# Value groups in two column halves, a lag of 29 slots, and a reordered prologue in a fused attention and expert layer

## The diff under test

The lag goes from 27 to 29 slots, and the "max" jobs move one slot later. Value groups of the two rotary phases are issued as two column halves, the first two slots ahead of the second; so are groups from slot 256 on, except the last. In the prologue the rotary k products no longer wait for `wx`; the copy of `wx` into `wv_sb` moves behind the statistics of batch 1 and has a semaphore of its own. GpSimd makes two of the residual steps of the first k. The rows of k that hold ones are now written by an extra product, so that two ScalarE copies of whole banks replace two of 48 rows by 1,024 columns. Batch 1 is normalised on VectorE after the first q, no longer on GpSimd. The q products of batch 1 move from slots 8 and 10 to 22 and 24, its value products from 22 and 25 to 9 and 29.

```diff
-SHIFT_LAG = 27
+SHIFT_LAG = 29
...
+def value_steps(quad, tile):
+    at = value_slot(quad, tile)
+    if quad < B * QUADS:
+        return [(at - 2, quad, tile, slice(0, S // 2)), (at, quad, tile, slice(S // 2, S))]
+    if at >= ALL_UNITS and (quad, tile) != (PHASES * QUADS - 1, NT - 1):
+        return [(at, quad, tile, slice(0, S // 2)), (at + 2, quad, tile, slice(S // 2, S))]
+    return [(at, quad, tile, slice(0, S))]
...
-            (8, "q_rope", 1), (10, "q_swap", 1), (22, "v0", 1), (25, "v1", 1)]
+            (9, "v0", 1), (22, "q_rope", 1), (24, "q_swap", 1), (29, "v1", 1)]
...
-    jobs += [(QUNITS * n + 19, "max", n) for n in range(PHASES * QUADS)]
+    jobs += [(QUNITS * n + 20, "max", n) for n in range(PHASES * QUADS)]
...
+            by_pool = b > 0 or w == "k"
-            (dve if b == 0 else pool).append((steps[2], f"rest_{w}", r))
+            (pool if by_pool else dve).append((steps[2], f"rest_{w}", r))
...
-            (dve if b == 0 else pool).append((steps[4], f"lo_{w}", r))
+            (pool if by_pool else dve).append((steps[4], f"lo_{w}", r))
...
+    pool.append((-8, "blanks", 0))
...
                 for j in range(QUAD):
-                    mm = pe.matmul(o_ps[32 * j:32 * j + 32, :],
+                    mm = pe.matmul(o_ps[32 * j:32 * j + 32, part],
                                    vt[p][:, tile, QUAD * gh + j, 16 * w:16 * w + 32],
-                                   weights[:, QUAD * (quad % 2) + j, tile, :],
+                                   weights[:, QUAD * (quad % 2) + j, tile, part],
...
-                    pe.wait_ge(wx_landed, 16)
-                    if name[0] == "k" and name != "k_plain":
+                    if name in ("k_rope", "k_swap"):
                         taken(pe, "merge", 0)
+                    else:
+                        pe.wait_ge(wx_landed, 16)
...
+                        if which == 1 and part == 0:
+                            pe.matmul(to[:, slot, :], ones_place, kt[0][:, 0, :], start=True, stop=False)
...
-                        for ab in range(2):
-                            rows = slice(HALF * ab, HALF * ab + HROWS)
-                            act.activation(kt[0][rows, 0:FIRST_SLOTS, :], score_ps[rows, 0:FIRST_SLOTS, :],
-                                           ACT.Copy).then_inc(first_taken, 1)
+                        for at in range(FIRST_SLOTS):
+                            act.activation(kt[0][:, at, :], score_ps[:, at, :], ACT.Copy).then_inc(first_taken, 1)
...
-                dve.wait_ge(wx_landed, 16)
-                dve.tensor_copy(wv_sb[:, PLAIN, :], wx_sb[:, 4, :])
...
                 moments_of(1)
+                dve.wait_ge(wx_landed, 16)
+                dve.tensor_copy(wv_sb[:, PLAIN, :], wx_sb[:, 4, :]).then_inc(wv_made, 1)
...
                         dve.tensor_copy(qt[0][:, k, :], shift_ps[:, k, :]).then_inc(first_taken, 1)
+                        spread_of_x(1)
...
                 blank_rows(kt[0], 1.0)
+                blank_values(phase(ROPE, 0))
                 spread(0)
                 pool.wait_ge(xn_done[0], NT)
                 for which in (1, 0):
                     make_places(which)
+                spread(1)
                 blank_rows(qt[0], 0.0)
```

More of the change, by code:

```diff
@@ L205, in at_slot @@
 def at_slot(table, slot):
-    return [(name, k) for at, name, k in table if at == slot]
+    return [entry[1:] for entry in table if entry[0] == slot]
 def need(eng, semaphore, value):
@@ L271, in layer_kernel @@
         places = [of.rearrange("p (k s c) -> p k s c", k=3, s=FIRST_SLOTS) for of in places_bf]
+        ones_f32 = weights[:, 2 * QUAD - 1, 2, 0:64]
+        ones_place = ones_f32.bitcast(BF16)
         negmax = sb("negmax", [128, 2, NT, 2, 2])
@@ L320, in layer_kernel @@
         wx_landed = sem("wx_landed")
+        wv_made = sem("wv_made")
         factors_landed = sem("factors_landed")
@@ L564, in shift, with value @@
                           qt[p % 2][row:row + ROWS, i // 2, :], start=True, stop=True).then_inc(shifted, 1)
-            def value(quad, tile):
+            def value(quad, tile, part):
                 p, gh, w = quad // QUADS, quad % QUADS // 2, quad % 2
@@ L571, in value @@
                     pe.wait_ge(clipped, NT * (quad - B * QUADS) + tile + 1)
-                if tile == 0:
+                if tile == 0 and part.start == 0:
                     taken(pe, "v0", p % B)
@@ L579, in value @@
                 for j in range(QUAD):
-                    mm = pe.matmul(o_ps[32 * j:32 * j + 32, :],
+                    mm = pe.matmul(o_ps[32 * j:32 * j + 32, part],
                                    vt[p][:, tile, QUAD * gh + j, 16 * w:16 * w + 32],
-                                   weights[:, QUAD * (quad % 2) + j, tile, :],
-                                   start=(w == 0 and tile == 0), stop=(w == 1 and tile == NT - 1))
-                mm.then_inc(valued, 1)
+                                   weights[:, QUAD * (quad % 2) + j, tile, part],
+                                   start=(w == 0 and tile == 0 and part.start == 0),
+                                   stop=(w == 1 and tile == NT - 1 and part.stop == S))
+                if part.stop == S:
+                    mm.then_inc(valued, 1)
             def side(name, k):
@@ L615, in side @@
                     taken(pe, "merge", 0)
+                    pe.wait_ge(wv_made, 1)
                     for half in range(2):
@@ L682, in place_first @@
                     for slot in range(FIRST_SLOTS):
+                        if which == 1 and part == 0:
+                            pe.matmul(to[:, slot, :], ones_place, kt[0][:, 0, :], start=True, stop=False)
                         mm = pe.matmul(to[:, slot, :], places[which][:, part, slot, :], parts[0][:, part, :],
-                                       start=(part == 0), stop=(part == 2))
+                                       start=(part == 0 and which == 0), stop=(part == 2))
                 mm.then_inc(first_full[which], 1)
@@ L702, in _ @@
             second = [(at + EXPERTS_STEP, name, k) for at, name, k in JOBS if name[:3] == "exp"]
-            values = [(value_slot(quad, tile), quad, tile) for quad in range(PHASES * QUADS) for tile in range(NT)]
+            values = [step for quad in range(PHASES * QUADS) for tile in range(NT) for step in value_steps(quad, tile)]
             for slot in range(FIRST_SLOT, END_SLOT):
@@ L714, in _ @@
                     shift(slot - SHIFT_LAG)
-                for quad, tile in at_slot(values, slot):
-                    value(quad, tile)
+                for quad, tile, part in at_slot(values, slot):
+                    value(quad, tile, part)
                 for name, k in at_slot(second, slot):
@@ L902, in moments_of, with spread_of_x @@
                     dve.bn_aggr(moments[:, b, tile, :], stats[:, b, tile, :]).then_inc(moments_done, 1)
+            def spread_of_x(b):
+                dve.wait_ge(rstd_done, b + 1)
+                for tile in range(NT):
+                    dve.tensor_scalar(xn[b][:, tile, :], x_in[b][:, tile, :], moments[:, b, tile, 0:1],
+                                      ln_rstd[:, b, tile:tile + 1], ALU.subtract, ALU.mult).then_inc(xn_done[b], 1)
             def begin():
@@ L908, in begin @@
                 moments_of(0)
[L909 to L912, removed]
+                spread_of_x(0)
                 dve.wait_ge(ident_landed, 16)
@@ L1033, in _ @@
                         dve.wait_ge(hi_done[k], 2 - which)
+                        dve.wait_ge(rest_done[k], 1)
                         dve.tensor_tensor(rest[k % 2][:, which, :], roped[k][:, which, :], parts[k % 2][:, HI, :],
@@ L1039, in _ @@
                         dve.wait_ge(mid_done[k], 2 - which)
+                        dve.wait_ge(lo_done[k], 1)
                         dve.tensor_tensor(parts[k % 2][:, LO, :], rest[k % 2][:, which, :], parts[k % 2][:, MID, :],
@@ L1077, in begin, with blank_rest @@
                     make_places(which)
+                spread(1)
                 blank_rows(qt[0], 0.0)
+            def blank_rest():
+                blank_values(phase(PLAIN, 0))
                 for e in range(EPG):
                     pool.memset(rank0[:, :, e:e + 1], float(EPG - 1 - e)).then_inc(ready, 1)
-                spread_of_x(1)
-                for a in range(2):
-                    blank_values(phase(a, 0))
                 for a in range(2):
@@ L1093, in make_places @@
                     .then_inc(places_zero, 1)
-                pool.wait_ge(places_zero, 2 - which)
+                if which:
+                    pool.memset(ones_f32, 0.0).then_inc(places_zero, 1)
+                pool.wait_ge(places_zero, 3 - which)
                 if which:
@@ L1101, in make_places @@
                         copying = pool.tensor_copy(to[:, slot, :, term, :], of[:, slot])
+                if which:
+                    for a in range(2):
+                        row = HALF * a + HROWS
```

(3 more changed lines are left out.)

## The computation

```python
xn = _layernorm(x)                       # (16, 512, 128)
# plain attention: q, k, v from one product
scores = einsum('bhqd,bhkd->bhqk', q, k) * scale
exp_x = exp(clip(scores - max, -50.0, 50.0))
attn = exp_x / (sum(exp_x) + EPS)
out = (attn @ v) @ Wout.T
# layer with rotary attention: k and v through a product of two factors
q = rope(xn @ Wq); k = rope(xn @ Wk_c @ Wk); v = xn @ Wv_c @ Wv
sa = (softmax(q @ k.T / sqrt(8)) @ v) @ Wo
y = rmsnorm(xn + sa, norm1_w)
# shared expert and top 2 of 8 experts on y, then a second rmsnorm
return x + plain_attention(xn) + layer(xn)
```

## Baseline

| what | before |
|---|---|
| time, median of three | 320.35 us |
| time of the profiled execution | 319.12 us |
| its span on the slowest core | 317.0 us (cores: 313.3 to 317.1) |
| TensorE busy | 273.5 us (86%) |
| VectorE busy | 240.3 us (76%) |
| ScalarE busy | 200.8 us (63%) |
| GpSimd busy | 129.7 us (41%) |
| one row maximum on VectorE (L890), x256 | 683 ns |
| one exponential on ScalarE (L737), x247 | 600 ns |
| start of the first score product | 23.36 us |
| start of the first shift product | 50.68 us |
| granted clock, 24 to 60 us | 0.76 |
| granted clock, 60 to 220 us | 1.00 |

### One profiled run, no edit

The page is one execution under the profiler, slowest core; times in us unless marked ns, Lnnn a source line. Parts: engine busy times, 40 slices in busy tenths (PEclk is TensorE's granted clock), DMA queues, the critical chain, the costliest instruction groups (busy, mean ns, idle before and its releaser), DMA issues.

```text
span 317.0 us, 4583 instructions; the slowest of 8 cores (313.3 to 317.1 us)
## 1 busy us (share of the span) xinstructions
PE 273.5 (86%) x1448; PEld 84.2 (27%) x1448; DVE 240.3 (76%) x389; ACT 200.8 (63%) x425; POOL 129.7 (41%) x247
## 2 busy tenths in 40 slices
PE   6958658999998999989998999997888789998894
PEld 2422123222222232232223332232223133222212
DVE  3654957778798779848977899887999588986562
ACT  1152126678778768866765767875765276878871
POOL 4998530021100105231353148564766304545620
PEclk9986958799999999999999999999999799999999
DMA  5165006251561330520011200000000000000100
GB/s 142 51 170 159 21 1 169 65 168 33 220 152 53 98 109 1 126 77 2 0 44 60 91 19 2 1 2 3 0 4 0 1 3 2 1 2 0 37 0 33
DMA packets 12719, 16.80 MB, mean 53 GB/s; under 512 B 2156, under 2 KB 9004, under 8 KB 12556
## 3 DMA queue, kind: packets, MB, share of 16 engines
q1 hardware_dynamic: 12696, 16.52, 18.3%
HBM read 9.40 MB, written 6.82 MB: 51 GB/s over the span
## 4 chain that ended last, share of the span: by engine, by line
PE 55%; POOL 15%; DVE 12%; ACT 8%; issue 8%; DMA 1%; POOLq 0%; DVEq 0%; ACTq 0%
PE o_ps L580 14%; PE score_ps L550 12%; PE shift_ps L562 6%; DVE negmax L890 6%; ACT weights L737 5%; PE side_ps L667 5%; PE side_ps L674 5%; PE side_ps L613 3%; PE side_ps L594 2%; PE side_ps L655 2%; POOL roped L1196 2%; DVE weights L949 2%; POOL xn L1127 2%; POOL hidden L1184 2%; PE side_ps L641 1%
## 5 line engine op out<-in xcount | busy, mean ns | idle before, releaser
L890 DVE TENSOR_REDUCE negmax<-score_ps 128x1 f32<-128x512 f32 x256 | 164.0, 683 | 50.3 <-PE score_ps L550 49.4
L737 ACT ACTIVATE weights<-shift_ps 128x512 f32<-128x512 f32 x247 | 139.3, 600 | 65.4 <-PE shift_ps L562 63.9
L562 PE MATMUL shift_ps<-qt,kt 64*128 64x512 bf16 x247 | 85.9, 387 | 10.8 <-ACT weights L737 10.3
L550 PE MATMUL score_ps<-kt,qt 64*128 64x512 bf16 x256 | 85.5, 395 | 6.7 <-DVE negmax L890 5.4
L580 PE MATMUL o_ps<-weights,vt 128*32 128x512 f32 x512 | 69.2, 612 | 2.8 <-ACT o_sb L753 1.1
L949 DVE TENSOR_SCALAR weights<-weights 128x2048 f32<-128x2048 f32 x31 | 43.7, 1412 | 5.6 <-ACT weights L737 5.6
L550 PEld LDWEIGHTS score_ps<-kt,qt 64*128 64x128 bf16 x256 | 19.8, 95 | 98.4 <-DVE negmax L890 66.6
L1142 POOL CAST max_parts<-negmax 128x16 bf16<-128x16 f32 x16 | 4.0, 248 | 80.9 <-DVE negmax L890 80.8
L1196 POOL TENSOR_TENSOR roped<-roped 128x512 f32<-128x512 f32 (+2 forms) x24 | 23.0, 957 | 24.9 <-ACT roped L823 23.6
L562 PEld LDWEIGHTS shift_ps<-qt,kt 64*128 64x128 bf16 x247 | 18.9, 93 | 33.8 <-ACT weights L737 28.8
L823 ACT ACTIVATE roped<-side_ps,gate 128x128 f32<-128x128 f32 x64 | 18.3, 370 | 5.1 <-PE side_ps L674 5.1
(11 more groups left out here) (140 smaller groups left out, 281.0 us busy)
## 6 DMA issues: line engine op xcount, KB each, us to landing
kt<-k_dram SPq DMA_DIRECT2D x30, 96.0 KB, 2.5
qt<-q_dram SPq DMA_DIRECT2D x30, 96.0 KB, 2.5
w_ffn_sb<-in_w_ffn_dram SPq DMA_DIRECT2D x1, 1797.0 KB, 8.3
k_dram<-k_parts SPq DMA_DIRECT2D x8, 192.0 KB, 3.0
q_dram<-q_parts SPq DMA_DIRECT2D x8, 192.0 KB, 3.2
k_dram<-k_parts SPq DMA_DIRECT2D x8, 128.0 KB, 2.4
q_dram<-q_parts SPq DMA_DIRECT2D x8, 128.0 KB, 2.7
x_in<-in_x_dram SPq DMA_DIRECT2D x2, 256.0 KB, 4.7
```

What stands on the lines that cost most here:

```text
L550: pe.matmul(score_ps[:, u % SCORE_BANKS, :], qt[p % 2][row:row + ROWS, i // 2, 128 * tile:128 * tile + 128], kt[p % 2][row:row + ROWS, i / ...
L562: pe.matmul(to, kt[p % 2][row:row + ROWS, i // 2, 128 * tile:128 * tile + 128], qt[p % 2][row:row + ROWS, i // 2, :], start=True, stop=Tru ...
L737: act.activation(weights[:, QUAD * (quad % 2) + j, tile, :], shift_ring(u)[0], ACT.Exp, scale=SCALE).then_inc(weighed, 1)
L890: dve.tensor_reduce(negmax[:, n % 2, tile, i % 2, i // 2:i // 2 + 1], score_ps[:, u % SCORE_BANKS, :], AX.X, ALU.max, negate=True).then_in ...
```

## A guess before measuring

Bounds: prologue's serial chain, VectorE's maxima in slots 0 to 27, then TensorE, ScalarE and VectorE waiting for each other in the rotary phases. 1.7 + 2.5 + 5 - 1.2 = 8.0 us less: 312.4 us, range 305.5 to 319.

## On the chip

The kernel needs nearly the same time, 0.46% more.

The kernel with the change takes 321.57 us (median of 20 runs, 320.37 to 323.73), against 320.27 us for the kernel before in the same runs (median of 20). The ratio is 1.0046, 95% interval 1.003 to 1.0062: slightly slower, by 1.3 us in the medians and 1.5 us by the ratio, where 8 us less was forecast.

What follows compares the result with a forecast made beforehand.

Steps and rivals of the forecast that it cites:

- Prologue: Serial chain up to the first score: k products no longer behind a VectorE copy, shorter ScalarE copies; 1.7 us less, net.
- Normalisation of batch 1 on VectorE: First slots: a VectorE normalisation of about 1.1 us comes in, cutting the hole's 3.3 us gain to 2.5 us net.
- The hole ahead of the first max job: First slots: TensorE stood 3.35 us there; moving batch 2's q products behind the job should save 3.3 us.
- Halves: Rotary phases: value groups issued as halves of 0.5 us save 0.15 to 0.2 us in each of 32 groups, 5 us.
- Two slots of lag: Tail: two added slots of lag, emptied at 0.6 us each, cost 1.2 us.
- The other side: Rotary phases: halves' 64-row/128-row changes cost TensorE 0.25 us per group, 8 us, giving 325 us; slower by over 1%: 0.08.

## Afterwards

### Why the prediction was wrong

The forecast was 312.4 us, 8 us less; measured was 321.57 against 320.27 us, ratio 1.0046 (1.003 to 1.0062). The main cause is two waits that the change brings in and that the forecast didn't have: VectorE's normalisation of the second batch beside GpSimd's memsets, and VectorE's wait for a square that GpSimd makes too late. With both taken away, by moving that GpSimd step three slots ahead and holding GpSimd's memsets for a few microseconds, the kernel took 317.59 us (four executions), ratio 0.9897 (0.9834 to 0.996), 4.8 us less than as changed by the ratios and 4.0 us by the medians. That is still not 312.4 us: the rest is that the three expected gains came to little or nothing.

- **Prologue, 1.7 us expected.** The step that failed is what was to be given back because two residual steps of the first k went to GpSimd; the forecast counted GpSimd's 1.15 us for a step, but not the memset that it stands behind. In the means of the eight cores ScalarE's first copy of k started 1.36 us earlier, but the first residual step started only 1.54 us behind the end of that copy, against 0.78 us before, and took 1.2 in place of 0.7 us. The second one ended 0.48 us later than before and the last product that places q 0.42 us later. The copy of k from PSUM took 1.06 in place of 2.04 us, as forecast, and gave that back. So the first score product started at 22.77 us in place of 22.80 us: no gain. The edits of the prologue were not undone one by one.
- **Normalisation of batch 1 on VectorE, 1.1 us expected.** The step that failed is this length, which the forecast set to about that of the same steps on batch 0. They took 3.45 us, because GpSimd ran memsets of 1.38 and 1.82 us beside them, and VectorE's steps ended with these. So the first maximum started at 26.00 us in place of 23.23 us. With the memsets held the four steps took 1.11 us, the first maximum started at 23.75 us, and the time was 319.45 us, 2.6 us less than as changed by the ratios and 2.1 us by the medians. The Trainium skill, SBUF — State Buffer, section "Who interferes with whom", says that whoever issues first, GpSimd or a VectorE instruction in a two-port mode, gets the shared pair of ports for the whole instruction and the other fully blocks. By that rule the steps should end just behind the memsets and take their usual time once these are moved; the traces agree: the memset ends at 25.90 us and the steps at 26.05 us, and without memsets they take 1.11 us.
- **The hole ahead of the first max job, 3.3 us expected.** TensorE had stood idle ahead of the first transpose of the maxima; the forecast took 2.5 us net of the normalisation, though 3.3 less 1.1 is 2.2. The hole went, as forecast, but the move that closed it was worth nothing at the end. With the projections of batch 1 put back in their old slots a hole of up to 2.73 us came back and the time was 319.56 us, 2.0 us lower than as changed; most of that difference stays open, as the mean span of the cores fell by 0.4 us only. The q products, 2.08 us on TensorE (at the lower granted clock) and 1.12 us, had only been put off from before the hole to the slots just ahead of the first exponential, and there a copy on ScalarE that waits for GpSimd stood ahead of the first exponentials. With that copy two slots later the first exponential started 1.7 us earlier and the time was 320.21 us, 1.2 to 1.4 us less than as changed, with intervals that touch. The forecast read an idle stretch as a gain without asking what takes its place.
- **Halves, 5 us expected.** The sign was right, the size was off. With whole groups in an otherwise unchanged kernel the time was 322.91 us, so all halves together are worth 1.3 to 1.6 us. Of the 32 groups for which the 5 us were forecast next to nothing is left: from the first exponential to number 128 the kernel took 112.98 us with halves and 112.87 us with whole groups. The gain is in the tail, where the last groups are halved too and for which the forecast had no term: from the last maximum to the last exponential 20.86 against 22.11 us. Where no side product stands between the groups the forecast of 0.15 to 0.2 us a group was right: 2.71 in place of 2.91 us for four slots. But it was counted for all 32 groups, and from exponential 80 to 128, where the side products stand, halves took 1.7 us more. About 0.9 us of that shows on the cores with a granted clock of 1.00 from 130 to 150 us; the rest goes with a granted clock of 0.91 there on four cores, where whole groups had 0.99 or 1.00. A half holds TensorE 0.57 us, not 0.50, and there are twice as many turns between the products of 64 rows and those of 32 columns: the first product of a group started 0.316 us (median) behind the start of the last score or shift product, where two such products that do not run side by side start about 0.22 us apart. The Trainium skill, TensorEngine Tiling (Array Packing), section "Key Properties", says that a change of tiling mode drains the engine; the 0.1 us that each turn takes here agrees in kind.
- **Two slots of lag, 1.2 us of cost expected.** What was left out is that the lag moves only the jobs that hang on it. The sum of squares of batch 0 moved to slot 112 on VectorE and the square it needs to 115 on GpSimd, behind a residual step and the split of the maxima, which stayed at 113, where the square had stood ahead of them. VectorE stood 2.24 us, TensorE 2.40 us, and from 122 to 130 us the granted clock was 0.79 or 0.80 on six cores, 0.66 on one and 1.00 on one, where it had been 1.00 on all before and was 1.00 on all once the square was moved. With the square three slots earlier the time was 319.42 us, 2.1 us less. The emptying of the two slots was priced about right: from the last maximum to the last exponential 20.86 us, with 27 slots 19.34 us, so 1.5 us. What the lag is worth in all was not isolated: with 27 slots alone the time was 321.42 us, as the transpose of the maxima, whose slot did not move, then fell among the side products, with 2.1 us of waits for banks.
- **The other side.** The rival of the forecast, that halves would cost TensorE 0.25 us for each group and give 325 us, had about the right cost (0.14 us of holding and 0.1 us of a turn) but not the right sum: whole groups were slower. The shorter blocks must give ScalarE and VectorE back about what they cost TensorE; this is inferred from the two times, not shown wait by wait.

### What to carry to other kernels

In a program of fixed slots, list for each step that moves which steps it now stands behind in its engine's own queue, and which of those wait for something later: a shift of two slots was enough for a wait of 2.2 us. Take the length of a step from a place where its neighbours do the same as in the new place; a VectorE step priced beside a quiet GpSimd was three times as long beside its memsets. An idle stretch is worth its length only if the work behind it isn't put off to where the next stage begins. And compare starts as means over the cores: the first score product of the kernel before lies anywhere from 20.38 to 24.33 us, and one core alone showed a gain of 0.62 us that the eight together do not have.

### What the runs showed of the hardware

- Four VectorE steps of fp32, SBUF to SBUF with a scalar per row, took 1.11 us alone and 3.45 us beside two GpSimd memsets; they ended 0.15 us behind the second of them. The memsets read nothing from SBUF, and still held them.
- A wait of 2.4 us on TensorE was followed on seven of eight cores by a stretch at the lower clock (1.2 GHz): on core 1 the granted clock was 0.79 on average from 122 to 130 us, against 1.00 where the wait was taken away. The eighth core waited 2.41 us too and kept 1.00 in that stretch. The windows views of the changed kernel and then of the one with the square moved, both core 1 (columns: stretch, length, busy time of each engine, granted clock, DMA):

```profile
122.00:130.00 8.00, 5.54 (x42) 1.60 (x41) 6.23 (x10) 5.04 (x11) 3.61 (x6) 0.79 0.02 4
```

```profile
122.00:130.00 8.00, 7.30 (x66) 2.31 (x65) 7.00 (x12) 7.47 (x17) 3.44 (x3) 1.00 0.17 40
```

- Four 32-column products of fp32 side by side hold TensorE 1.00 us at 512 columns and 0.57 us at 256 columns, at the granted clock of 1.00, so half the columns cost 57% of the time.
